# Softmax scores packed 128x256, probabilities divided before they are turned, and a new order of the attention and expert stages

## The chip, the cores and the metric

One core of one Trainium2 chip runs the whole program in float32. The metric is device time in microseconds (us). Engines: PE (TensorE, matmuls and transposes), DVE (VectorE), ACT (ScalarE), POOL (GpSimd) and SP (SyncE, which here only starts transfers). Each engine runs its own instructions in the order in which they are written; counters (semaphores) hold an engine until another has got far enough.

## The reference, cut to what matters

Four layers on x of 4 batches x 512 tokens x 256, each followed by a layer norm and a residual sum. The change touches the first two.

```
# attention: 16 heads, segments of 64 tokens, a memory carried from segment to segment
scores   = where(causal_mask, q k^T / sqrt(128), -inf)        # 64x64 per segment
att_dot  = softmax(scores) @ v
att_mem  = sigma_q @ mem / (sigma_q @ z)                      # sigma = elu + 1
delta    = v - sigma_k @ mem / (sigma_k @ z)
mem, z   = mem + sigma_k^T delta, z + sum(sigma_k)
out      = (beta att_mem + (1-beta) att_dot) @ Wo
# experts: each token has one of 8 (rows sorted by expert), and all pass a shared one
h = silu(x Wg) * (x Wu);  y = h Wd
```

The other two layers are projections, a running sum over the tokens and a linear map.

## The kernel before

**Attention.** Tokens are laid out in 4 groups g of 512 (two segments of each of the 4 batches). The code writes one body for each n from -1 to 16. Body n runs the memory chain of head n and, beside it, the projections of head n+1 and the output product of head n-1. So body -1 has only projections, scores and values (no chain), body 0 has no output product, body 15 has the chain alone with its output product, and body 16 only the end. I call them the first round, the second round, the 14 full bodies (1 to 14) and the last round.

The chain has 7 steps a head: PE reads the memories (`read_memories`, L1441), DVE makes delta (`deltas`, L620 and L626) and ACT copies what was read (`from_memory`, L1072), PE adds to the memories (`update_memories`, L1463), ACT copies them out of PSUM (`mem_copy`, L1083).

For a group of scores: PE makes 8 products of 64x64 (`scores`, L1382), DVE masks, takes the maximum and subtracts (`scores_shift`, L640 to L645), ACT takes exp into a 128x512 tile `pbd` that is block diagonal (`probs`, L1096), DVE sums the rows (`row_sums`, L656, L658), PE turns four 128x128 blocks (`turn_probs`, L1392), ACT copies them (`probs_turned`, L1037), PE multiplies by the values (`probs_values`, L1404), and DVE divides by the row sums and adds to the part from memory (`combine`, L596, L599). PE turns the sum (`turn_att`, L1414) for the output product (L1426). Values are made by `project_v` (L1359) and split by DVE (`values`, L667, L670).

Products share four PSUM banks. The tables PRODUCTS and BANKS say in which order and bank they come; PE waits before each product until its bank's last user is done (`freed`). The order on each engine is a hand-written list of calls.

**Experts.** 39 tiles of 128 rows: 6 shared ones (EARLY), 23 routed ones, 10 shared ones. For a tile PE turns the rows (L1575), makes gate and up (L1591), turns the hidden tile (L1603) and multiplies down (L1612). ACT copies the turned rows (L1203), takes silu (L1212), copies the hidden tile (L1216) and the result (L1220, L1242). DVE multiplies (`hidden`, L809) and makes the rows of shared tiles (L798). Rows of routed tiles come by DMA from DRAM, where POOL has scattered them; after the last routed tile POOL gathers the results by 16 indirect DMAs (L542). Most tiles run in loops of two.

Of the kernel before, what the change touches and what calls it, by code (L numbers as in the profile page):

```python
# [5 lines left out]
P = 128  # L6
B, S, D = 4, 512, 256
H, DK, SEG = 16, 128, 64
NSEG = S // SEG
# [24 lines left out]
PRODUCTS = [("k", 0), ("q", 0), ("aT", 3), ("q", 1), ("sc", 0), ("PV", 0), ("V", 0), ("Wo", 0), ("aT", 0), ("k", 1),  # L34
# [3 lines left out]
BANKS = [3, 0, 1, 2, 0, 3, 1, 2, 0, 3, 1, 2, 0, 3, 1, 2, 0, 3, 1, 2, 0, 3, 1, 0, 2, 3, 1, 0, 2, 3, 1, 0, 2]  # L38
# [44 lines left out]
def sandwich(nc, dram, out):  # L83
    with ExitStack() as ctx:
# [26 lines left out]
        rinv = sb("rinv", [P, 2, B, NJ])  # L111
# [29 lines left out]
        pbd = carve(B, NJ, P)  # L141
# [100 lines left out]
        rinv_ready = sem("rinv_ready")  # L242
        mem_written = sems("mem_written", 2)
# [121 lines left out]
        def _(sp):  # L365
# [50 lines left out]
            def load_rows(j, par):  # L416

                sp.wait_ge(x_turned, j + EARLY - 1)
                sp.dma_start(xrow[:, par], xs_d[ds(j * P, P), :]).then_inc(xs_loaded[par], 16)

            with sp.Fori(0, JOBS // 2) as pair:
                load_rows(pair * 2, 0)
                load_rows(pair * 2 + 1, 1)
            load_rows(JOBS - 1, 0)
# [20 lines left out]
        def _(pool):  # L445
# [6 lines left out]
            pool.memset(Y[:], 0.0).then_inc(consts, 1)  # L452
            pool.memset(pbd, 0.0).then_inc(consts, 1)
            pool.wait_ge(consts, 8)
# [3 lines left out]
            for half in range(2):  # L458
                pool.wait_ge(consts, 9 + half)
# [3 lines left out]
            pool.wait_ge(consts, 11)  # L463
            for b in range(B):
# [3 lines left out]
                                   ALU.pow).then_inc(x_rstd, 1)  # L468

# [12 lines left out]
            def body(n):  # L482
                plus_one(n, "k", 0)
                plus_one(n, "q", 0)
                plus_one(n, "q", 1)
                plus_one(n, "k", 1)
                plus_one(n, "q", 2)
# [42 lines left out]
            def store_y(j, par):  # L530
                pool.wait_ge(y_out, j + EARLY + 1)
                pool.dma_start(ys_d[ds(j * P, P), :], yj[:, par]).then_inc(y_stored[par], 16)

            with pool.Fori(0, JOBS // 2) as pair:
                store_y(pair * 2, 0)
                store_y(pair * 2 + 1, 1)
            store_y(JOBS - 1, 0)
# [14 lines left out]
        def _(dve):  # L552
# [21 lines left out]
            dve.wait_ge(consts, 11)  # L574
# [6 lines left out]
            def combine(n, g):  # L581
# [4 lines left out]
                m = (n.par + back) % 2  # L586
# [4 lines left out]
                dve.wait_ge(rinv_ready, n.count(B, g + 1 - B * back))  # L591
                w = work[n.BANK[name]]
                for jj in range(NJ):
                    if g == 0 and jj < 2:

                        ins = dve.tensor_scalar(fromm[:, 0, jj], w[:, jj * P:(jj + 1) * P], rinv[:, m, g, jj:jj + 1],  # L596
                                                None, ALU.mult)
                    else:
# [3 lines left out]
                ins.then_inc(freed[n.BANK[name]], 1)  # L602
# [46 lines left out]
            def row_sums(n, g):  # L649
# [4 lines left out]
                nth = g + 1 + B * (1 - late)  # L654
                dve.wait_ge(probs_ready, n.count(B, nth))
                dve.tensor_reduce(rowsum[:, g], pbd[:, g], AX.X, ALU.add).then_inc(sum_ready, 1)  # L656
                dve.wait_ge(sum_ready, n.count(B, nth))
                dve.reciprocal(rinv[:, n.par if late else 1 - n.par, g], rowsum[:, g]).then_inc(rinv_ready, 1)  # L658
# [29 lines left out]
            def body(n):  # L688
# [3 lines left out]
                sigmas(n, "q", 0)  # L692
                scores_shift(n, 0)
                combine(n, 0)
                row_sums(n, 3)
                sigmas(n, "k", 0)
                deltas(n, 2)
                values(n, 0)
                deltas(n, 3)
                sigmas(n, "q", 1)  # L700
                combine(n, 1)
                sigmas(n, "k", 1)
                row_sums(n, 0)
                deltas(n, 4)
                scores_shift(n, 1)
                values(n, 1)
                scores_shift(n, 2)
                deltas(n, 5)
                sigmas(n, "k", 2)
                values(n, 2)  # L710
                row_sums(n, 1)
                combine(n, 2)
                sigmas(n, "q", 2)
                deltas(n, 6)
                sigmas(n, "k", 3)
# [3 lines left out]
                row_sums(n, 2)  # L719
# [73 lines left out]
            def norm_row(u, t, par):  # L793

                if not (isinstance(u, int) and u < 2):

                    dve.wait_ge(x_turned, u - 1)
# [1001 lines left out]
```

## Time and profile before

| what | value |
|---|---|
| time, median of 3 runs | 1266.62 us (1266.46 to 1269.68) |
| profiled execution, its own time | 1274.76 us |
| its span in the trace | 1273.1 us |
| PE busy | 1188.1 us, 93% of the span |
| DVE busy | 757.3 us, 59% |
| ACT busy | 609.9 us, 48% |
| mean granted clock of TensorE | 0.972 |

Busy time is the union of an engine's instructions. A group's busy time can be less than count times mean, since matmuls overlap in the array: the pitch from one group's start to the next group's start is what a group costs PE.

### The profile page before, as it was taken

How to read it: one execution, taken by the hardware profiler on the slowest of the kernel's cores; microseconds unless marked ns; L12 is line 12 of the kernel's file. 1: busy time of each engine (PE TensorE's matmuls, PEld its weight loads, DVE VectorE, ACT ScalarE, POOL GpSimd, SP SyncE). 2: the span in 40 equal slices, each digit the busy share in tenths (PEclk: the TensorE clock that was granted, in tenths of full speed). 3: DMA queues.
4: the chain of work that ended last, by engine and by line, in shares of the span. 5: the costliest groups of instructions: out<-in, count | busy, mean ns of one | idle time of the engine just before them, and what ended most of it. 6: DMA issues, size and time to landing. Idle time of an engine off the chain costs nothing.

```text
span 1273.1 us, 21314 instructions
## 1 busy us (share of the span) xinstructions
PE 1188.1 (93%) x7444; PEld 886.6 (70%) x7445; DVE 757.3 (59%) x2122; ACT 609.9 (48%) x1479; POOL 224.8 (18%) x247
## 2 busy tenths in 40 slices
PE   5999999999999999999999999976999999987984
PEld 3677788778777887788778877866555555553543
DVE  5675765767657667586576675757501111285687
ACT  3565755756657557575575575632222222231010
POOL 4211211111112111111111111012320000521111
PEclk9999999999999999999999999986899999998998
DMA  8000000000000000000000000207611111211012
GB/s 285 13 1 14 14 1 14 13 2 14 1 14 14 1 13 14 1 14 1 13 14 1 14 1 1 67 1 285 244 55 41 41 41 33 75 42 58 1 34 66
DMA packets 44222, 50.03 MB, mean 39 GB/s; under 512 B 3448, under 2 KB 39936, under 8 KB 44000
## 3 DMA queue, kind: packets, MB, share of 16 engines
q1 hardware_dynamic: 41488, 41.57, 10.0%
q0 software_dynamic: 2640, 7.21, 1.7%
q8 instruction: 58, 0.95, 0.3%
q14 instruction: 36, 0.29, 0.1%
HBM read 36.45 MB, written 12.32 MB: 38 GB/s over the span
## 4 chain that ended last, share of the span: by engine, by line
PE 82%; DVE 8%; issue 3%; POOL 3%; ACT 2%; DMA 1%; SPq 0%; POOLq 0%; ACTq 0%; DVEq 0%
PE work L1344 18%; PE work L1426 9%; PE work L1591 9%; PE work L1359 9%; PE readp L1441 8%; PE memp L1463 6%; PE work L1404 5%; PE memp L1612 4%; PE work L1382 3%; PE work L1371 2%; PE work L1392 2%; PE work L1414 2%; PE memp L1737 1%; POOL Y L542 1%; DVE arena L739 1%
## 5 line engine op out<-in xcount | busy, mean ns | idle before, releaser
L1344 PE MATMUL work<-arena,wqkv 128*128 128x512 f32 x512 | 248.6, 610 | 1.2 <-ACT arena L1025 0.7
L479 POOL TENSOR_TENSOR arena<-arena,ones_s 128x512 f32<-128x512 f32 x128 | 132.6, 1042 | 658.8 <-ACT arena L1051 539.3
L1072 ACT ACTIVATE arena<-readp,rden 64x128 f32<-64x128 f32 x448 | 138.3, 357 | 39.7 <-DVE rden L620 35.1
L1591 PE MATMUL work<-arena 128*128 (+1 forms) x312 | 148.0, 618 | 6.6 <-ACT arena L1203 5.8
L1083 ACT COPY mem<-memp 128x258 f32<-128x258 f32 x224 | 73.0, 378 | 164.2 <-PE memp L1463 138.3
L626 DVE SCALAR_TENSOR_TENSOR delta<-readp,rden,arena 64x128 f32<-64x128 f32 x384 | 134.5, 350 | 9.6
L1344 PEld LDWEIGHTS work<-arena,wqkv 128*128 128x128 f32 x512 | 88.2, 191 | 73.6 <-issue 64.2
L1441 PEld LDWEIGHTS readp<-mem,arena 128*128 128x128 f32 x896 | 114.3, 192 | 31.2 <-issue 28.7
L620 DVE RECIPROCAL rden<-readp 128x2 f32<-128x2 f32 x224 | 38.0, 170 | 159.0 <-PE readp L1441 154.3
L809 DVE TENSOR_TENSOR arena<-arena,work 128x512 f32<-128x512 f32 x39 | 26.8, 687 | 169.8 <-ACT arena L1212 169.8
L1359 PE MATMUL work<-wqkv,arena 128*128 128x128 f32 x1024 | 124.9, 275 | 0.0
L1441 PE MATMUL readp<-mem,arena 128*128 128x129 f32 x896 | 119.6, 276 | 1.8 <-ACT mem L1083 1.8
L1426 PE MATMUL work<-arena 128*128 128x256 f32 x512 | 119.5, 392 | 0.7 <-ACT arena L1111 0.7
L1359 PEld LDWEIGHTS work<-wqkv,arena 128*128 128x128 f32 x1024 | 119.5, 192 | 0.5 <-issue 0.5
L1426 PEld LDWEIGHTS work<-arena 128*128 128x128 f32 x512 | 115.7, 306 | 1.6 <-ACT arena L1111 0.9
L1051 ACT COPY arena<-work 128x512 f32<-128x512 f32 x128 | 73.8, 590 | 81.0 <-PE work L1344 80.8
L1591 PEld LDWEIGHTS work<-arena 128*128 128x128 f32 x312 | 57.8, 195 | 73.8 <-issue 68.9
L685 DVE SCALAR_TENSOR_TENSOR arena<-arena 128x256 f32<-128x256 f32 x192 | 92.3, 509 | 7.5 <-POOL arena L479 5.7
L1212 ACT ACTIVATE arena<-work 128x512 f32<-128x512 f32 x39 | 23.3, 597 | 130.2 <-PE work L1591 130.2
L1037 ACT COPY arena<-work 128x512 f32<-128x512 f32 x128 | 74.1, 593 | 12.2 <-PE work L1371 11.3
L1463 PE MATMUL memp<-delta,arena 64*128 64x129 f32 x768 | 68.8, 297 | 8.3 <-DVE delta L626 8.3
L1058 ACT ACTIVATE arena<-work 128x512 f32<-128x512 f32 x128 | 75.9, 608 | 0.7
(165 smaller groups left out, 1660.9 us busy)
## 6 DMA issues: line engine op xcount, KB each, us to landing
arena<-in_L_ffn_w_gate_up_dram SPq DMA_DIRECT2D x8, 1024.0 KB, 14.3
arena<-in_L_ffn_w_down_dram SPq DMA_DIRECT2D x8, 512.0 KB, 12.4
arena<-rows_by_expert SPq DMA_DIRECT2D x23, 128.0 KB, 2.0
outputs_by_expert<-arena POOLq DMA_DIRECT2D x23, 128.0 KB, 2.0
arena<-in_L_attn_x_dram SPq DMA_DIRECT2D x4, 512.0 KB, 5.7
wqkv<-in_L_attn_Wq_dram SPq DMA_DIRECT2D x16, 128.0 KB, 2.3
wqkv<-in_L_attn_Wk_dram SPq DMA_DIRECT2D x16, 128.0 KB, 2.4
wqkv<-in_L_attn_Wv_dram SPq DMA_DIRECT2D x16, 128.0 KB, 2.4
```

Of the source, the lines that this page charges most:

```text
L479: pool.tensor_tensor(plus1[:, qk], raw[:, qk, g], ones_s[:].to_broadcast([P, S]), ALU.add).then_inc(plus1_done[c], 1)
L626: ins = dve.scalar_tensor_tensor(out=delta[o, p, 0:DK], in0=readp[r][k, p, 0:DK], scalar=rden[k, i % 2, b:b + 1], in1=vb[o, n.par, g, jj + ...
L685: ins = dve.scalar_tensor_tensor(out=a, in0=a, scalar=1.0, in1=x, op0=ALU.min, op1=ALU.max)
L1037: act.copy(dst, w).then_inc(freed[k], 1)
L1058: act.activation(sigma_places(1 - n.par, g, qk), like(work[k][:], qk), ACT.Exp).then_inc(freed[k], 1)
L1072: ins = act.activation(fromm[o, g % 2, jj + p], readp[r][o, p, 0:DK], ACT.Copy, scale=rden[o, i % 2, b:b + 1])
L1344: ins = pe.matmul(w[:], wqkv[:, m, qk, x], xT[:, x, g], start=(x == 0), stop=(x == DC - 1))
L1359: ins = pe.matmul(w[:, j * P:(j + 1) * P], xT[:, c, g, j * P:(j + 1) * P], wqkv[:, m, 2, c], start=(c == 0), stop=(c == DC - 1))
L1426: ins = pe.matmul(w[:, 0:D], tokens[:, c], wo[:, c], start=(c == 0), stop=(c == H - 1))
L1441: ins = pe.matmul(readp[r][:, p, 0:MEM], sqk[:, n.par, g, 2 * (jj + p) + r], mem[:, 2 * r + p, 0:MEM], start=True, stop=True)
L1463: ins = pe.matmul(memp[r][:, p, 0:MEM], skt[own(r), n.par, g, jj + p], rhs, start=(i == 0 and p == 0), stop=False, skip_group_check=True)
L1591: ins = pe.matmul(work[2 * par + half][:], xj[:, par, c * P:(c + 1) * P], wgu[:, e, c, half * F:(half + 1) * F] if isinstance(e, int) else ...
```

## The change

Scores of a group go into one 128x256 block (two 64x64 blocks side by side for a pair of segments), exp is one instruction of 128x256, a new step of DVE multiplies the probabilities by the inverse sums before PE turns them, PE turns two 128x128 blocks a group instead of four, ACT copies the halves into a block-diagonal `pt` with two copies of 64x256, and `combine` is one addition. Tiles hold batches 2t and 2t+1. PRODUCTS, BANKS and the order on every engine are new. The expert loops are written out, and PE turns the next tile's rows ahead of `down` instead of behind it; ACT copies them ahead of the result. Two memsets of POOL move behind the first norms.

```diff
-PRODUCTS = [("k", 0), ("q", 0), ("aT", 3), ("q", 1), ("sc", 0), ("PV", 0), ("V", 0), ("Wo", 0), ("aT", 0), ("k", 1),
+PRODUCTS = [("q", 0), ("k", 0), ("aT", 3), ("q", 1), ("PV", 0), ("sc", 0), ("V", 0), ("Wo", 0), ("aT", 0), ("k", 1),
...
             def turn_probs(n, g):
                 if not n.makes(("PT", g)):
                     return
-                pe.wait_ge(probs_ready, n.count(B, g + 1 + B * int(g < B - 1)))
+                pe.wait_ge(probs_scaled, n.count(B, g + 1 + B * int(g < B - 1)))
                 w, done = into(n, ("PT", g))
-                for j in range(NJ):
-                    ins = pe.transpose(w[:, j * P:(j + 1) * P], pbd[:, g, j], ident[:])
+                for i in range(2):
+                    ins = pe.transpose(w[:, i * P:(i + 1) * P], pr[:, g, i], ident[:])
...
 row_sums:
-                dve.tensor_reduce(rowsum[:, g], pbd[:, g], AX.X, ALU.add).then_inc(sum_ready, 1)
+                dve.tensor_reduce(rowsum[:, g], p, AX.X, ALU.add).then_inc(sum_ready, 1)
...
+                dve.tensor_tensor(p, p, rinv[:, g].unsqueeze(2).to_broadcast([P, NJ, SEG]),
+                                  ALU.mult).then_inc(probs_scaled, 1)
...
 combine:
-                for jj in range(NJ):
...
-                        ins = dve.scalar_tensor_tensor(out=fromm[:, g % 2, jj], in0=w[:, jj * P:(jj + 1) * P],
-                                                       scalar=rinv[:, m, g, jj:jj + 1], in1=fromm[:, g % 2, jj],
-                                                       op0=ALU.mult, op1=ALU.add)
...
+                dve.tensor_tensor(fromm[:, g % 2, both], fromm[:, g % 2, both], w[:, both],
+                                  ALU.add).then_inc(freed[n.BANK[name]], 1)
...
 probs:
-                for half in range(2):
-                    o = slice(SEG * half, SEG * half + SEG)
-                    ins = act.activation(pbd[o, g, :, SEG * half:SEG * half + SEG], sm[o, g % 2], ACT.Exp,
-                                         scale=SCALE)
+                act.activation(pr[:, g].rearrange("p i c -> p (i c)"), sm[:, g % 2].rearrange("p j c -> p (j c)"),
+                               ACT.Exp, scale=SCALE).then_inc(probs_ready, 1)
...
 probs_turned:
-                if n.makes(("PT", g)):
-                    copy_out(n, ("PT", g), pt[:, n.par if g == B - 1 else 1 - n.par, g])
...
+                for r in range(2):
+                    ins = act.copy(pt[own(r), n.par if g == B - 1 else 1 - n.par, g, :, r * SEG:(r + 1) * SEG],
+                                   work[k][own(r), 0:NJ * SEG].rearrange("p (j c) -> p j c", j=NJ))
...
             def shared_tile(n, par):
                 turn_hidden(n - 1, par)
                 gate_up(n, 1 - par, E)
+                turn_norm(n + 1, par)
                 down(n - 1, par, E)
-                turn_norm(n + 1, par)
```

Three places of the new order carry the prediction. First PE in the first round, from the first scores on. Before: L1382 is scores(0), L1359 project_v(0), then the projections k(1), q(2).

```order
L1382 MATMUL work0<-arena 64x64 [waits freed0,raw_ready_k,raw_ready_q]
L1382 MATMUL work0<-arena 64x64 x7
L1359 MATMUL work1<-wqkv,arena 128x128 x8
L1344 MATMUL work3<-arena,wqkv 128x512 [waits freed3]
L1344 MATMUL work3<-arena,wqkv 128x512
```

After (lines are 24 lower): scores(0) go to bank 2, and k(1) wants that same bank.

```order
L1361 MATMUL work2<-arena 64x64 [waits freed2,raw_ready_k,raw_ready_q]
L1361 MATMUL work2<-arena 64x64 x7
L1335 MATMUL work3<-wqkv,arena 128x128 x8
L1320 MATMUL work2<-arena,wqkv 128x512 [waits freed2]
L1320 MATMUL work2<-arena,wqkv 128x512
```

So k(1) now waits for DVE to have taken scores(0) out of bank 2. On DVE at the same place, before: sigma of q(0), the scores, sigma of k(0), then the values.

```order
L685 SCALAR_TENSOR_TENSOR arena<-arena 128x4x64 [waits plus1_done_q,freed0,beta_e]
L685 SCALAR_TENSOR_TENSOR arena<-arena 128x4x64
L640 TENSOR_TENSOR arena<-work0,mask 128x256 [waits filled0]
L643 TENSOR_REDUCE rowmax<-arena 128x4 [waits freed0]
L645 TENSOR_TENSOR arena<-arena,rowmax 128x256 [waits max_ready]
L685 SCALAR_TENSOR_TENSOR arena<-arena 128x4x128 [waits plus1_done_k,freed3]
L667 TENSOR_TENSOR arena<-work1,arena 128x4x128 [waits filled1]
L670 TENSOR_TENSOR arena<-work1,arena 128x512 [waits vb_ready]
```

After: the values first (they wait for project_v(0), bank 3), then sigma of k(0), then the scores (L633 is the first step).

```order
L664 TENSOR_TENSOR arena<-work3,arena 128x4x128 [waits filled3,beta_e]
L667 TENSOR_TENSOR arena<-work3,arena 128x512 [waits vb_ready]
L682 SCALAR_TENSOR_TENSOR arena<-arena 128x4x128 [waits plus1_done_k,freed2]
L633 TENSOR_TENSOR arena<-work2,mask 128x256 [waits filled2]
L636 TENSOR_REDUCE rowmax<-arena 128x4 [waits freed2]
L638 TENSOR_TENSOR arena<-arena,rowmax 128x256 [waits max_ready]
L650 TENSOR_REDUCE rowsum<-arena 128x4 [waits probs_ready]
L652 RECIPROCAL rinv<-rowsum 128x4 [waits sum_ready]
L654 TENSOR_TENSOR arena<-arena,rinv 128x256 [waits rinv_ready]
```

The scores' first step has moved behind three others, and the multiply L654 is new. The third place is PE in the expert stage, around the first routed tile. Before, down (L1612) stands ahead of the turn of the sorted rows (L1575, which waits for their DMA, `xs_loaded0`).

```order
L1591 MATMUL work<-arena 128x512 [waits h_ready,xj_copied]
L1591 MATMUL work<-arena 128x512 x3
L1612 MATMUL memp<-arena 128x256 [waits y_out,hT_copied]
L1612 MATMUL memp<-arena 128x256 x3
L1575 MATMUL readp<-ident,arena 128x128 [waits xj_copied,xs_loaded0]
L1575 MATMUL readp<-ident,arena 128x128
L1603 MATMUL memp<-ident,arena 128x128 [waits hT_copied,h_ready,experts_loaded]
```

After, it stands behind it (L1587 is down, L1553 the turn of the rows).

```order
L1568 MATMUL work<-arena 128x512 [waits h_ready,xj_copied]
...
L1553 MATMUL readp<-ident,arena 128x128 [waits xj_copied,xs_loaded0]
...
L1587 MATMUL memp<-arena 128x256 [waits y_out,hT_copied]
L1587 MATMUL memp<-arena 128x256 x3
```

The four matmuls of down have changed places with the two transposes, in this tile and in all others.

## Rows read from the trace of the kernel before

**Rows 1.** The page's chain by engine, and one window (length, then busy us and count)
```profile
PE 82%; DVE 8%; issue 3%; POOL 3%; ACT 2%; DMA 1%; SPq 0%; POOLq 0%; ACTq 0%; DVEq 0%
...
62.00:815.00 753.00, 751.62 (x5660) 600.84 (x5659) 513.07 (x1419) 467.74 (x1165) 121.06 (x117) 1.00 0.03 8
```

**Rows 2.** Timeline of PE in one full body: start, length, engine, line, tile
```profile
519.55 7.36 PE L1426 MATMUL work<-arena 128*128 128x256 f32 x32
...
535.82 0.60 PE L1392 MATMUL work<-ident,arena 128*128 128x128 f32 x4
536.25 1.06 PE L1441 MATMUL readp<-mem,arena 128*128 128x129 f32 x8
...
570.83 1.37 PE L1426 MATMUL work<-arena 128*128 128x256 f32 x5
```

**Rows 3.** Groups by form: busy us, mean ns of one, idle before
```profile
L626 DVE SCALAR_TENSOR_TENSOR delta<-readp,rden,arena 64x128 f32<-64x128 f32 x384 | 134.5, 350 | 9.6
L599 DVE SCALAR_TENSOR_TENSOR arena<-work,rinv,arena 128x128 f32<-128x128 f32 x224 | 63.7, 344 | 4.2 <-PE work L1404 3.5 <-ACT arena L1072 0.4
L670 DVE TENSOR_TENSOR arena<-work,arena 128x512 f32<-128x512 f32 x64 | 44.3, 692 | 2.2
L656 DVE TENSOR_REDUCE rowsum<-arena 128x4 f32<-128x512 f32 x64 | 43.4, 679 | 19.1 <-ACT arena L1096 19.1
L645 DVE TENSOR_TENSOR arena<-arena,rowmax 128x256 f32<-128x256 f32 x64 | 32.5, 508 | 2.2
L643 DVE TENSOR_REDUCE rowmax<-arena 128x4 f32<-128x256 f32 x64 | 26.9, 420 | 2.2
L1096 ACT ACTIVATE arena<-arena 64x256 f32<-64x256 f32 x128 | 53.1, 415 | 2.3
```

**Rows 4.** Timeline of PE and DVE in the first round
```profile
31.02 5.32 PE L1344 MATMUL work<-arena,wqkv 128*128 128x512 f32 x12
...
31.39 0.68 DVE L667 TENSOR_TENSOR arena<-work,arena 128x512 f32<-128x512 f32 x1
...
32.70 0.75 DVE L685 SCALAR_TENSOR_TENSOR arena<-arena 128x256 f32<-128x256 f32 x2
...
45.15 1.98 PE L1344 MATMUL work<-arena,wqkv 128*128 128x512 f32 x4 [0.24 <-ACT arena L1037]
```

**Rows 5.** PE's wait in the second round
```profile
65.83 0.72 PE L1463 MATMUL memp<-delta,arena 64*128 64x129 f32 x8 [1.38 <-DVE delta L626]
```

**Rows 6.** The end of the attention
```profile
849.68 0.62 ACT L1072 ACTIVATE arena<-readp,rden 64x128 f32<-64x128 f32 x2 [0.18 <-DVE rden L620]
...
851.18 1.13 DVE L599 SCALAR_TENSOR_TENSOR arena<-work,rinv,arena 128x128 f32<-128x128 f32 x4 [1.54 <-PE work L1404]
```

**Rows 7.** One routed tile, all engines
```profile
981.47 0.60 PE L1603 MATMUL memp<-ident,arena 128*128 128x128 f32 x4
981.72 0.38 ACT L1203 COPY arena<-readp 128x256 f32<-128x256 f32 x1
...
982.27 3.70 PE L1591 MATMUL work<-arena 128*128 x8 [0.19 <-ACT arena L1203]
...
985.80 1.89 PE L1612 MATMUL memp<-arena 128*128 x8
...
986.63 0.69 DVE L809 TENSOR_TENSOR arena<-arena,work 128x512 f32<-128x512 f32 x1 [5.58 <-ACT arena L1212]
...
987.53 0.38 PE L1575 MATMUL readp<-ident,arena 128*128 128x128 f32 x2
```

**Rows 8.** PE where the first sorted rows arrive
```profile
935.55 0.44 PE L1575 MATMUL readp<-ident,arena 128*128 128x128 f32 x2 [1.87 <-DMA arena<-rows_by_expert]
...
936.76 5.17 PE L1591 MATMUL work<-arena 128*128 x8 [0.34 <-ACT arena L1203]
```

**Rows 9.** POOL's last gather, and PE's wait behind it
```profile
1110.18 0.95 POOL L542 DMA_INDIRECT Y<-outputs_by_expert,arena  x1 [0.30 <-issue]
...
1116.78 0.44 PE L1575 MATMUL readp<-ident,arena 128*128 128x128 f32 x2 [3.80 <-DVE arena L798]
```

More of the change, by code:

```diff
@@ L418, in load_rows @@
                 sp.wait_ge(x_turned, j + EARLY - 1)
[L419 to L424, printed above, removed]
+                sp.dma_start(xrow[:, par], xs_d[j * P:(j + 1) * P, :]).then_inc(xs_loaded[par], 16)
+            for j in range(JOBS):
+                load_rows(j, j % 2)
             for p in range(NT // 2):
@@ L458, in _ @@
             for half in range(2):
[L459 removed]
+                pool.wait_ge(consts, 7 + half)
                 pool.affine_select(out=mask[SEG * half:SEG * half + SEG, :], in_=mask[SEG * half:SEG * half + SEG, :],
@@ L531, in store_y @@
                 pool.wait_ge(y_out, j + EARLY + 1)
[L532 to L537, printed above, removed]
+                pool.dma_start(ys_d[j * P:(j + 1) * P, :], yj[:, par]).then_inc(y_stored[par], 16)
+            for j in range(JOBS):
+                store_y(j, j % 2)
             pool.wait_ge(y_stored[0], 16 * ((JOBS + 1) // 2))
@@ L691, in body @@
                 deltas(n, 1)
[L692 to L695, printed above, removed]
+                values(n, 0)
                 sigmas(n, "k", 0)
                 deltas(n, 2)
-                values(n, 0)
+                combine(n, 0)
+                scores_shift(n, 0)
+                row_sums(n, 3)
+                row_sums(n, 0)
+                sigmas(n, "q", 0)
+                sigmas(n, "q", 1)
                 deltas(n, 3)
-                sigmas(n, "q", 1)
                 combine(n, 1)
+                sigmas(n, "q", 2)
+                deltas(n, 4)
                 sigmas(n, "k", 1)
-                row_sums(n, 0)
-                deltas(n, 4)
                 scores_shift(n, 1)
+                scores_shift(n, 2)
+                sigmas(n, "k", 2)
                 values(n, 1)
-                scores_shift(n, 2)
                 deltas(n, 5)
-                sigmas(n, "k", 2)
+                row_sums(n, 1)
                 values(n, 2)
-                row_sums(n, 1)
+                sigmas(n, "k", 3)
                 combine(n, 2)
-                sigmas(n, "q", 2)
+                row_sums(n, 2)
                 deltas(n, 6)
-                sigmas(n, "k", 3)
                 values(n, 3)
@@ L880, in _ @@
                     norm_row(n + 2, n + 2, n % 2)
-            with dve.Fori(0, JOBS // 2) as pair:
-                for par in range(2):
-                    hidden(pair * 2 + (EARLY + par), par)
+            for n in range(EARLY, LATE - 1):
+                hidden(n, n % 2)
             norm_row(LATE, EARLY, LATE % 2)
@@ L1199, in row_turned @@
                 act.wait_ge(x_turned, u + 1)
-                if not (isinstance(u, int) and u < 2):
+                if u >= 2:
                     act.wait_ge(x_used, u - 1)
@@ L1379, in scores @@
                 w, done = into(n, ("sc", g))
-                for i in range(NSEG):
-                    c = slice(i * SEG, (i + 1) * SEG)
-                    ins = pe.matmul(w[own(i), (i // 2) * SEG:(i // 2 + 1) * SEG], raw[:, 0, g, c], raw[:, 1, g, c],
-                                    start=True, stop=True)
+                for i in range(2):
+                    for r in range(2):
+                        for t in range(2):
+                            x = (4 * i + 2 * t + r) * SEG
+                            ins = pe.matmul(w[own(t), (2 * i + r) * SEG:(2 * i + r + 1) * SEG],
+                                            raw[:, 0, g, x:x + SEG], raw[:, 1, g, x:x + SEG], start=True, stop=True)
                 ins.then_inc(done, 1)
@@ L1570, in turn_row @@
             def turn_row(u, par):
-                if not (isinstance(u, int) and u < 2):
+                if u >= 2:
                     pe.wait_ge(xj_copied, u - 1)
@@ L1585, in gate_up @@
                 pe.wait_ge(xj_copied, n + 1)
-                if not (isinstance(n, int) and n < 2):
+                if n >= 2:
                     pe.wait_ge(h_ready, n - 1)
@@ L1598, in turn_hidden @@
                 pe.wait_ge(h_ready, n + 1)
-                if not (isinstance(n, int) and n == 0):
+                if n:
                     pe.wait_ge(hT_copied, n)
@@ L1607, in down @@
                 pe.wait_ge(hT_copied, n + 1)
-                if not (isinstance(n, int) and n == 0):
+                if n:
                     pe.wait_ge(y_out, n)
@@ L1680, in _ @@
                     turn_norm(n + 1, (n + 1) % 2)
+                down(n - 1, (n - 1) % 2, last)
+                last, this = this, later_one
             def turn_x2(p):
@@ L1700, in _ @@
                     turn_x2(t - EARLY - X2_LAG)
-                down(n - 1, (n - 1) % 2, E)
                 if t + 1 < NT:
@@ L1706, in _ @@
                     turn_norm(n + 1, (n + 1) % 2)
+                down(n - 1, (n - 1) % 2, E)
             for p in range(NT - EARLY - X2_LAG + 1, NT // 2):
```

200 lines of the change are left out of this document (86 added, 114 removed), and 6 rows, old and new, of the table PRODUCTS.

## The prediction

> **What bounds the kernel now.** I read the page's chain by engine first: 82% of the span is PE's work, so a microsecond of PE that goes is worth up to a microsecond [rows 1]. Then the windows, to see where that holds. From 62 to 815 us PE is busy for 751.6 of 753 us, while DVE has 513 and ACT 468: the full bodies of the attention run at PE's pace, and the other two follow with a third of their time free. In the experts' tiles there is a small wait in each [rows 7]. Then the timeline. One full body lasts from one output product to the next, 570.83 - 519.55 = 51.28 us, and in it four transposes cost PE the pitch 536.25 - 535.82 = 0.43 us, not the 0.60 of the row's own length [rows 2]. So it is PE's order and the places where PE waits that decide; DVE and ACT count only where they come late.
>
> **Transposes.** Two of four go, 0.215 us a group, four groups a head, 0.86 us a body. PE is gapless in the 14 full bodies, so this is 14 x 0.86 = 12.0 us, if DVE and ACT keep up. Their load changes so. DVE: `combine` was 4 x 0.344 and becomes one addition of 128x512 out of PSUM, as L670, 0.692 (-0.68); the row sum was 0.679 over 512 columns and goes over 256 (as L643, 0.420; -0.26); the new multiply is 128x256 as L645, 0.51 [rows 3]. Sum about -0.4 us a group. ACT: two exps of 0.415 become one of as many columns on 128 partitions (-0.4), one copy becomes two of the size of L1096 (about +0.25) [rows 3]. Neither is fuller than before. But there is a new chain: exp, sum, inverse, multiply, then PE. To see whether a step comes late I laid PE's groups of the new list end to end with the pitches of the old timeline, and each step of DVE and ACT behind the one ahead of it. The closest call: DVE after the fifth reading of the memories has deltas (4 x 0.350 and two inverses, 1.9 us), the sums of group 1 (1.15), the values of group 2 (2 x 0.69), a sigma (0.7) and `combine` of group 2 (0.69), which frees bank 0. That ends 42.9 us into the body, and PE wants bank 0 for the turn of group 1 at 43.5. Others have 0.3 to 0.5 us left: the last turn of keys behind the values of group 3, values of group 3 behind the exp of q(3). I find no wait. The shortest margin is an estimate from 20 steps, so a wait of up to some tenths a head is within its error; that is a rival below.
>
> **First round.** Here the new order has a price. After project_v(0) PE goes straight on with k(1) at 31.02 [rows 4]. Now k(1) wants bank 2, held by scores(0), and DVE takes these only behind the values (0.68 + 0.69, which cannot begin before project_v is done, about 31.2) and sigma of k(0) (0.75) [rows 3, 4]; the first step of the scores is some 0.45. 31.2 + 1.4 + 0.75 + 0.45 = 33.8: a wait of 2.8 us. Its cover in a full body is the output product of 7.2 us behind project_v [rows 2], which this round has not. Following the same lists to the end of the round I find further waits of 0.8 (exp of k(1)), 1.6 (values(1)), 0.4 and 0.9 us, 6.5 in all. The old round has some 1.7 of such waits by its pitches, three of them like the one at 45.15 [rows 4]. Less 0.65 for three groups of transposes: +4.15. POOL now serves the first norm before it clears the big tiles, which gives a tenth or two; I take +4.0.
>
> **Second round.** Before, PE waits 1.38 us for delta [rows 5]. Now the turn of group 0 stands behind its `combine`, and that behind values(0), sigma, and deltas(2) on DVE: 1.4 + 0.7 + 1.9 + 0.9 after project_v, 4.9, of which the reading of the memories covers 0.9, less latencies counted twice: 4.3 us of wait, again with no output product to cover. Behind it 1.1 us for the copy of the memories (ACT sits in probs(0)) and 0.4 for delta. 5.8 - 1.4 - 0.86 = +3.5.
>
> **Clock of the first rounds.** Where PE had stood still for 1.87 us, the eight matmuls of the next gate and up took a pitch of 941.77 - 936.76 = 5.0 us against 985.80 - 982.27 = 3.53 in a quiet tile [rows 7, 8]: half clock for a while, +1.5 us. After the 1.38 us of [rows 5] nothing is seen. The two new waits of 2.8 and 4.3 us can each cost 1.5; between 0 and 3.0 I take +1.6, as the second one partly falls on work that waits anyway. The Trainium skill (TensorE: Matmul & The Clock Gate, Part 1: The HAM clock gate) says that the throttled clock is the default and activity releases it; by that rule each of the two stands would be paid in full, +3.0 in place of +1.6, which speaks against this change. The trace agrees for the stand of 1.87 us and not for that of 1.38.
>
> **Last round.** It is bound by the chain. PV(3) now stands ahead of the last reading, so DVE's last `combine` waits for the copy of what was read, done at 849.68 + 0.62 = 850.3, and not till 851.18 for PV(3); it is 0.69 for 1.13 [rows 3, 6]: -1.3. Three earlier links lose a product between copy and reading (about -0.5 each), one gains 0.5: together -2.3.
>
> Attention: -12.0 + 4.0 + 3.5 + 1.6 - 2.3 = -5.2 us.
>
> **Experts, a tile.** The hidden turn is 4 transposes, 0.43 us, yet gate and up start 982.27 - 981.47 = 0.80 later: they wait for ACT's copy of the next rows, 981.72 to 982.10 [rows 7]. With the rows turned ahead of down, that copy is done under down's 1.73 us. Saved 0.37, up to 0.43 where the pitch is 0.86. New cover for the hidden tile: DVE is done with it at 986.63 + 0.69 = 987.32, and PE wants it 0.22 + 1.73 us behind 985.80, at 987.75, as before [rows 7]. 21 routed tiles lie between the two fixed arrivals: -8.0. The 6 early shared tiles give nothing: the sorted rows arrive at 935.5 by DVE's and POOL's chain, which does not hang on PE, and PE only waits longer [rows 8]. Moreover down, 1.73 us, used to be done before that wait and is now behind it; since it also hides the copy, the cost is 1.73 - 0.5 - 0.2 = +1.0. At the end of the routed tiles the same happens: PE waits 3.80 us for rows that hang on POOL's gathers [rows 9], which move with the routed tiles; down behind the wait costs 1.5 there. The 4 tiles behind it save 0.25 each, as DVE has little room: -1.0. Sum -8.0 + 1.0 + 1.5 - 1.0 = -6.5. Writing out the loops by itself: nothing, the pitch already is what the matmuls need but for the wait named. Front memsets, transfers and the last two layers: nothing, they keep their order.
>
> **Sum.** -5.2 - 6.5 = -11.7 us. The profiled execution took 1274.8, so this kernel's own would take 1263.1; the median of the runs shown lies 8.1 lower, and on it the sum is 1254.9. I predict 1255.
>
> **Rivals.**
> *Everything pays.* All 64 groups save (-13.8), all 39 tiles save 0.38 (-14.8), new waits in the first rounds are hidden: 1238. Against it: the bank table is plain, and two arrivals are fixed. 0.09.
> *Only the first rounds are misjudged*, DVE gets there sooner: -12.0 - 1.7 - 2.3 - 6.5 = -22.5, 1244. 0.13. For it: the second round's long wait rests on my reading of two lists, no row shows it.
> *Small waits in each full body*, 0.5 us x 14, since margins are 0.3 to 0.5 us: 1255 + 7 = 1262. 0.13. For it: the multiply adds a step whose like, L645, averages 0.51 us.
> *Slower.* DVE's chain between the fifth and sixth reading ends late by more than its 0.6 us margin, holding bank 0. From a wait of 1.1 us a body the kernel is slower by over 0.3%: 14 x 1.1 = 15.5. With 1.6 us: 1255 + 22 = 1277. Against it: DVE has 240 of 753 us free [rows 1]. 0.08.
> *The forecast*, 1250 to 1260: 0.57.
>
> **How the numbers follow.** A measurement of this kernel can tell about 0.3% (3.8 us) from no change, so faster means below 1262.8. Forecast, both fast rivals and a quarter of the small waits: 0.82. The rest of the small waits: 0.10. Slower 0.08. Range 1242 to 1266: it reaches to 1244 and 1262 with 2 and 4 us for the clock's bounds, and leaves out 1238 and 1277.
>
> **What the profile after would show.** Body pitch 50.4 us by the output products, PE gapless in the full bodies. Waits of 2.5 to 3 us ahead of k(1) in the first round and about 4 us ahead of the first turn of group 0 in the second, followed or not by slow matmuls. Routed tiles of 5.92 us for 6.30. Longer waits at the two arrivals, about 5 us each. I am wrong if the full bodies keep 51.3 (waits of DVE or ACT there), if the first two rounds together last no longer than before, or if the tiles show a new wait for the hidden tile.

## The result, and the profile after

| | before | changed |
|---|---|---|
| median of the runs | 1271.44 us (7 runs, 1266.46 to 1275.37) | 1263.25 us (7 runs, 1261.13 to 1263.68) |
| ratio | 1 | 0.9936, 95% from 0.9912 to 0.9961 |
| the same once more (changed_again) | 1272.28 us (11 runs) | 1263.11 us (6 runs), 0.9923, from 0.9899 to 0.9947 |
| span of the first profile | 1273.1 us | 1259.4 us |
| mean granted clock over the runs | 0.9730 (16 runs) | 0.9684 (7) and 0.9687 (6) |

The kernel is 8 to 9 us faster, where -11.7 was forecast. The predicted 1255 lies 8.2 us too low for two reasons: the three runs shown had a median of 1266.62, and with more runs that of the same kernel is 1271.44; and 3.5 us of the forecast gain are missing. The profiled executions, in which the stretches below are read, are single ones and not the medians: 1274.76 us before, 1261.13 for the changed kernel and 1265.28 for changed_again.

The table cuts the profile at points that both kernels have: first projection (L1344, now L1320), output products of body 1, 15 and 16, gate and up of tiles 0, 7, 28 and 35, end of PE's work. Starts, and differences of starts, in us.

| stretch | before | changed | changed_again | forecast | came |
|---|---|---|---|---|---|
| start to first projection | 21.17 | 26.47 | 26.45 | 0 | +5.3 |
| to Wo(1): first, second round | 88.20 | 96.40 | 97.64 | +9.1 | +8.2, +9.4 |
| to Wo(15): 14 bodies | 712.52 | 699.91 | 699.91 | -12.0 | -12.6 |
| to gate(0): last round and on | 74.21 | 69.88 | 72.56 | -2.3 | -4.3, -1.7 |
| to gate(7): early tiles, first arrival | 48.42 | 48.68 | 47.26 | +1.0 | +0.3, -1.2 |
| to gate(28): 21 routed tiles | 132.22 | 122.22 | 122.22 | -8.0 | -10.0 |
| to gate(35): second arrival | 49.23 | 50.15 | 51.03 | +1.5 | +0.9, +1.8 |
| to the end | 137.33 | 135.85 | 136.64 | -1.0 | -1.5, -0.7 |
| sum | 1263.30 | 1249.56 | 1253.71 | -11.7 | -13.7, -9.6 |

**The start.** Timelines of DVE, POOL and PE in the changed kernel. POOL's two memsets now follow its inverse deviations, and so run beside DVE's norms, not behind them:

```profile
14.56 9.21 DVE L555 TENSOR_SCALAR arena<-arena,mv,rstd 128x256 f32<-128x256 f32 x8
...
15.78 3.61 POOL L467 MEMSET arena<- 128x4096 f32 x1
19.33 3.65 POOL L468 MEMSET Y<- 128x4096 f32 x1
...
23.83 1.97 PE L1288 MATMUL work<-ident,arena 128*128 128x128 f32 x8 [5.87 <-DVE arena L555]
26.47 7.95 PE L1320 MATMUL work<-arena,wqkv 128*128 128x512 f32 x12 [0.68 <-ACT arena L1019]
```

One norm alone, from a narrower window, and the line's durations (min, median, max):

```profile
19.46 3.67 DVE L555 TENSOR_SCALAR arena<-arena,mv,rstd 128x256 f32<-128x256 f32 x1
...
L555 DVE TENSOR_SCALAR arena<-arena,mv,rstd x11: 396/406/3674, 11.8 to 23.4; 128x256 f32<-128x256 f32 x11
```

The median norm is 0.41 us; this one is 3.67, and stands under the memset of 3.65. The norm stood still for nearly all of the memset; two of the eight are that long (9.21 us for all eight, 2.84 in the kernel before).

**First and second round.** PE's waits of over 0.4 us up to the second round's:

```profile
39.64 5.42 PE L1320 MATMUL work<-arena,wqkv 128*128 128x512 f32 x12 [2.51 <-DVE arena L633]
45.50 1.98 PE L1320 MATMUL work<-arena,wqkv 128*128 128x512 f32 x4 [0.44 <-ACT arena L1052]
52.89 2.05 PE L1335 MATMUL work<-wqkv,arena 128*128 128x128 f32 x16 [1.30 <-DVE arena L667]
57.84 2.05 PE L1335 MATMUL work<-wqkv,arena 128*128 128x128 f32 x16 [0.52 <-ACT arena L1052]
61.49 0.63 PE L1347 MATMUL work<-ident,arena 128*128 128x128 f32 x4 [0.77 <-DVE arena L667]
77.92 0.66 PE L1393 MATMUL work<-ident,arena 128*128 128x128 f32 x4 [3.89 <-DVE arena L594]
...
79.16 3.58 PE L1320 MATMUL work<-arena,wqkv 128*128 128x512 f32 x4
```

These are the waits forecast as 2.8, 0.8, 1.6, 0.4, 0.9 and 4.3. The last row is four projections in 3.58 us, where the second row has 1.98: half clock behind the long wait (granted clock 0.66 from 79 to 84 us).

**A full body.** The output product starts, and the turns of groups 3 and 0 between; then the window that answers to [rows 1].

```profile
526.07 7.37 PE L1405 MATMUL work<-arena 128*128 128x256 f32 x32
...
549.48 0.38 PE L1371 MATMUL work<-ident,arena 128*128 128x128 f32 x2
549.70 1.06 PE L1420 MATMUL readp<-mem,arena 128*128 128x129 f32 x8
...
576.47 7.37 PE L1405 MATMUL work<-arena 128*128 128x256 f32 x32
...
62.00:815.00 753.00, 749.11 (x5597) 597.28 (x5596) 507.00 (x1334) 454.24 (x1180) 127.79 (x120) 1.00 0.03 9
```

A body is 576.47 - 526.07 = 50.40 us for 51.28 [rows 2], two transposes 0.22. (The 14th is shorter in both kernels, 44.72 for 45.97.) PE stands still for 3.9 of 753 us, and those are the second round's wait: the bodies stayed gapless. DVE has 507 for 513 [rows 1].

**Experts.** A routed tile, then PE at the two arrivals, which answer to [rows 7 to 9]:

```profile
982.08 3.60 PE L1568 MATMUL work<-arena 128*128 x8
985.51 0.38 PE L1553 MATMUL readp<-ident,arena 128*128 128x128 f32 x2
985.73 1.89 PE L1587 MATMUL memp<-arena 128*128 x8
987.46 0.60 PE L1579 MATMUL memp<-ident,arena 128*128 128x128 f32 x4
...
930.15 0.69 PE L1553 MATMUL readp<-ident,arena 128*128 128x128 f32 x2 [3.49 <-DMA arena<-rows_by_expert]
...
1103.32 0.69 PE L1553 MATMUL readp<-ident,arena 128*128 128x128 f32 x2 [7.06 <-DVE arena L794]
```

3.43 + 0.22 + 1.73 + 0.44 = 5.82 us, with no wait. Gate and up take 985.51 - 982.08 = 3.43 of pitch for 3.53 in [rows 7].

### The profile page after: what moved, and what is told of

It reads as the page before. It is cut to its first block, busy times and chain, and to the rows that moved or that the text cites. A ratio compares the mean times of both kernels' runs of the same rounds, so it can differ in the third digit from the quotient of the medians.

```text
span 1259.4 us, 20404 instructions
## 1 busy us (share of the span) xinstructions
PE 1165.6 (93%) x7316; PEld 873.5 (69%) x7316; DVE 751.8 (60%) x2010; ACT 589.1 (47%) x1479; POOL 229.6 (18%) x247
## 4 chain that ended last, share of the span: by engine, by line
PE 83%; DVE 9%; issue 3%; POOL 3%; DMA 1%; ACT 1%; SPq 0%; POOLq 0%; DVEq 0%; ACTq 0%
PE work L1320 18%; PE work L1335 9%; PE work L1405 9%; PE work L1568 8%; PE readp L1420 8%; PE memp L1442 6%; PE memp L1587 5%; PE work L1383 4%; PE work L1361 3%; PE work L1347 2%; PE work L1393 2%; PE memp L1702 1%; POOL Y L540 1%; PE memp L1579 1%; PE work L1371 1%
## 5 line engine op out<-in xcount | busy, mean ns | idle before, releaser
L479 POOL TENSOR_TENSOR arena<-arena,ones_s 128x512 f32<-128x512 f32 x128 | 136.1, 1068 | 651.2 <-ACT arena L1045 385.8
L1320 PE MATMUL work<-arena,wqkv 128*128 128x512 f32 x512 | 250.7, 614 | 3.6 <-DVE arena L633 2.5
L1320 PEld LDWEIGHTS work<-arena,wqkv 128*128 128x128 f32 x512 | 88.5, 192 | 77.7 <-issue 65.3
L1568 PE MATMUL work<-arena 128*128 (+1 forms) x312 | 142.3, 599 | 0.0
L682 DVE SCALAR_TENSOR_TENSOR arena<-arena 128x512 f32<-128x512 f32 (+1 forms) x192 | 104.2, 570 | 25.9 <-POOL arena L479 25.4
L664 DVE TENSOR_TENSOR arena<-work,arena 128x512 f32<-128x512 f32 x64 | 44.3, 692 | 102.8 <-PE work L1335 100.9
L1045 ACT COPY arena<-work 128x512 f32<-128x512 f32 x128 | 73.4, 586 | 67.4 <-PE work L1320 67.2
L1088 ACT ACTIVATE arena<-arena 128x256 f32<-128x256 f32 x64 | 26.7, 417 | 115.1 <-DVE arena L638 114.0
L1587 PE MATMUL memp<-arena 128*128 (+1 forms) x312 | 77.1, 392 | 0.2 <-ACT arena L1212 0.2
L1052 ACT ACTIVATE arena<-work 128x512 f32<-128x512 f32 x128 | 76.0, 610 | 0.0
```

The lines of the kernel that those rows point to most:

```text
L479: pool.tensor_tensor(plus1[:, qk], raw[:, qk, g], ones_s[:].to_broadcast([P, S]), ALU.add).then_inc(plus1_done[c], 1)
L682: ins = dve.scalar_tensor_tensor(out=a, in0=a, scalar=1.0, in1=x, op0=ALU.min, op1=ALU.max)
L1052: act.activation(sigma_places(1 - n.par, g, qk), like(work[k][:], qk), ACT.Exp).then_inc(freed[k], 1)
L1320: ins = pe.matmul(w[:], wqkv[:, m, qk, x], xT[:, x, g], start=(x == 0), stop=(x == DC - 1))
L1568: ins = pe.matmul(work[2 * par + half][:], xj[:, par, c * P:(c + 1) * P], wgu[:, e, c, half * F:(half + 1) * F] if isinstance(e, int) else ...
L1587: ins = pe.matmul(mflat[1][:, 0:D], hcol[:, par, k * P:(k + 1) * P], wdn[:, e, k] if isinstance(e, int) else wdn_flat[:, ds(e * (FC * D) + ...
```

## The experiments

Ratios are to the kernel before, run in the same round; the changed kernel has 0.9936 and 0.9923.

**a1_memsets_early.**

```
+            pool.memset(Y[:], 0.0).then_inc(consts, 1)
+            pool.memset(pt, 0.0).then_inc(consts, 1)
...
             for b in range(B):
...
-            pool.memset(pt, 0.0).then_inc(consts, 1)
-            pool.memset(Y[:], 0.0).then_inc(consts, 1)
```

> The changed kernel with its two memsets (pt and Y) back at the front of POOL's list, where the kernel before had them, beside DVE's statistics instead of beside its norms. Theory (the memsets hold up DVE's norms while both run): the eight norms take about 2.8 us again instead of 9.2, the first projection starts at about 21.2 us instead of 26.5, the span falls from 1259.4 to about 1254, 0.4% of the time. The memset of pt is 1.8 us longer than the one it replaces, so if POOL's chain to the inverse deviations were tight the start would be at 23. Rival (the late start comes from something else, the loads of x or the new copies of the turned rows): the first projection stays at 26 us, and nothing moves.

Measured: 1259.53 us, 0.9897 (0.9876 to 0.9917). First projection at 22.74. All 16 norms are short again:

```profile
L555 DVE TENSOR_SCALAR arena<-arena,mv,rstd x16: 403/406/413, 10.8 to 19.4; 128x256 f32<-128x256 f32 x16
...
9.73 2.16 POOL L466 TENSOR_TENSOR rstd<-vareps,minushalf 128x4 f32<-128x4 f32 x2
...
6.53 1.86 DVE L567 TENSOR_SCALAR vareps<-mv 128x4 f32<-128x4 f32 x1
```

3.7 us come back, not 5.3. The second row tells the rest: POOL comes to the inverse deviations at 9.73, in the kernel before at 8.16, since the memset of pt is that much longer than that of pbd, and the first projection is later by the same 1.57. In the third row the memset (4.85 to 8.36) holds up an instruction of 128x4, 0.17 us otherwise, for 1.86.

**b1_memsets_late.** The kernel before, with

```
-            pool.memset(Y[:], 0.0).then_inc(consts, 1)
-            pool.memset(pbd, 0.0).then_inc(consts, 1)
...
                                    ALU.pow).then_inc(x_rstd, 1)
+            pool.memset(pbd, 0.0).then_inc(consts, 1)
+            pool.memset(Y[:], 0.0).then_inc(consts, 1)
```

> The kernel before with only one thing of the change: its two memsets moved behind the four inverse deviations on POOL, so that they run beside DVE's norms. Theory: the norms of the last batches stretch (2.84 us for eight becomes 7 to 9), the first projection moves from 21.2 to between 24.5 and 26.5 us (the memset of the block-diagonal tile is only half as long here), and the span grows by 3.5 to 5 us with nothing else changed. Rival (the memsets are harmless, as the prediction had it): 0 or a tenth or two less.

Measured: 1277.71 us, 1.0041 (1.0027 to 1.0054); first projection at 24.91 for 21.17, +3.7. One norm is again as long as a memset:

```profile
17.90 3.67 DVE L558 TENSOR_SCALAR arena<-arena,mv,rstd 128x256 f32<-128x256 f32 x1
```

With a1 this goes both ways: the place of the memsets sets 3.7 us of the late start. The other 1.6 goes with the memset of pt, 3.61 us where that of pbd takes 1.91 at the same place (a1 has the same 1.57 at the front).

**a2_dve_first.**

```
+                combine(n, 0)
+                scores_shift(n, 0)
                 values(n, 0)
                 sigmas(n, "k", 0)
                 deltas(n, 2)
-                combine(n, 0)
-                scores_shift(n, 0)
```

> The changed kernel with one edit on DVE: in each body combine(0) and the scores of group 0 come before values(0), sigma of k(0) and deltas(2), instead of behind them. Theory of the prediction (PE waits in the first round for the scores, in the second for combine(0), because DVE has other work first): the wait of 2.51 us ahead of k(1) in the first round falls to 0.5 or less, that of 3.89 us ahead of the turn of group 0 in the second round to 1 or less, together about -5 us and -1.5 more from the half clock that followed the second. It could cost some tenths a body in the full bodies, where values(0) and deltas(2) come 1.9 us later: the output product of 7.2 us covers them, so 0 is expected. Rival (the wait just moves to the next item, values or deltas(2), since DVE is what is full in these rounds): less than 2 us are won.

Measured: 1258.16 us, 0.9892 (0.9868 to 0.9915). From first projection to Wo(1) 93.20 us for 96.40 and 97.64; the bodies stay at 699.92. The waits of 2.51 and 3.89 are gone, but the values and delta come later:

```profile
50.54 3.22 PE L1335 MATMUL work<-wqkv,arena 128*128 128x128 f32 x16 [1.76 <-DVE arena L667]
...
61.25 1.88 PE L1320 MATMUL work<-arena,wqkv 128*128 128x512 f32 x4
...
76.42 0.72 PE L1442 MATMUL memp<-delta,arena 64*128 64x129 f32 x8 [2.65 <-DVE delta L619]
```

So 3.2 to 4.4 us were won, where the theory had 6.5 with the clock. The 6.4 us of the two waits went, but 3.6 came back at DVE's next items: all waits of over 0.4 us in the two rounds are 6.6 us, 9.4 before this edit. The rival is right for that part. The half clock did not go, it moved. In the first round sixteen products behind the wait of 1.76 take 3.22 us for 2.05, and only 0.7 us is won up to the projections of the second row (61.95 in the changed kernel); in the second round the projections behind the wait take 1.98 us for 3.58, and the other 2.5 us are won there.

**a3_down_at_arrivals.**

```
-            turn_sorted(0, 0, 16)
             down(EARLY - 2, 0, E)
+            turn_sorted(0, 0, 16)
```

and the same for the turn of the first late shared tile.

> The changed kernel with down ahead of the turn of the rows at two tiles only: the one that waits for the first sorted rows, and the one that waits for the first late shared rows; ACT likewise. Theory of the prediction (down's 1.73 us was done under those waits and is now behind them): the waits of 3.49 and 7.06 us fall by 1.7, and the span by 1.0 + 1.5 = 2.5 us, from 1259.4 to 1257. Rival (the stretch behind a wait is set by the clock that the wait brings, or the arrivals move with PE): less than 1 us, since a longer busy stretch only shifts the wait.

Measured: 1260.00 us, 0.9909 (0.9889 to 0.9930). At the first arrival the wait is 1.66 and gate(7) follows the rows by 7.41 us, for 11.19 and 9.59: -2.2 to -3.8 where 1.0 was forecast (down ran at half clock there, 3.62 us for 1.89). The second half of the edit stood at the wrong tile: the long wait is five tiles later, and stayed 6.77.

**a6_down_second_wait.** The same exchange at the right tile.

```
+                if t == 10:
+                    down(n - 1, (n - 1) % 2, E)
                 if t + 1 < NT:
                     turn_norm(n + 1, (n + 1) % 2)
+                if t != 10:
-                down(n - 1, (n - 1) % 2, E)
+                    down(n - 1, (n - 1) % 2, E)
```

> The changed kernel with down ahead of the turn of the rows at one tile, the one at which PE waits 7.06 us for the rows that DVE makes behind POOL's gathers (the run a3 had moved it five tiles too early). Theory (down was done under that wait before): the wait falls from 7.06 to about 5.3 us, the start of the next tile comes 1.5 us sooner, the span is 1.5 us shorter. Rival (half clock: PE has then less to do at half clock behind the wait, so more is won): up to 2.5 us. Rival (nothing, since the rows' arrival moves too): 0.

Measured: 1262.83 us, 0.9936 (0.9917 to 0.9955). The wait is 5.33, and gate(28) to gate(35) takes 48.52 us for 50.15 and 51.03, as the theory says. In the time it can't be seen (1263.25 and 1263.11 for the changed kernel): the last layers took 99.5 us in this profile, 98.2 and 98.9 in those of the changed kernel.

**a7_residual_later.**

```
-        X2_FROM = 2
+        X2_FROM = 3
```

> The changed kernel with the work on the residual rows (sums, norms, turns of pairs) begun one tile later on DVE, PE and ACT, so that DVE makes two more tiles' rows before it waits for POOL's gathers. Theory (PE's wait of 7.06 us is DVE standing in order behind the gathers, which take 1.25 us each and are fixed by the routed tiles' end; the faster tiles reach that place 10 us sooner, the gathers do too, but the last tile's share grows): that wait falls to about 1 us; one more pair is left for the end, where a pair takes 3.5 to 4.5 us, so the net is -2 us, with less half clock. Rival (the end is bound by the chain of pairs, so what is won there is lost here): 0 to +2.

Measured: 1259.62 us, 0.9905 (0.9886 to 0.9925), some 3.6 us better by the medians; by the ratios 2 to 4 us, with intervals that overlap.

```profile
1105.61 0.44 PE L1553 MATMUL readp<-ident,arena 128*128 128x128 f32 x2 [1.25 <-DVE arena L794]
```

Gate(28) to gate(35) is 7.9 us shorter, the rest 4.3 longer. The wait was DVE standing behind POOL's gathers; 5.8 of its 7.06 us go, and about half of what the stretch gains is lost again at the end.

**a4_old_tile_order.** Loops written out as in the changed kernel, order inside a tile as before.

```
-                turn_norm(n + 1, par)
                 down(n - 1, par, E)
+                turn_norm(n + 1, par)
```

> The changed kernel with the experts' loops still written out, but with the order of the kernel before inside each tile: down ahead of the turn of the next rows on PE, the result ahead of the copied rows on ACT. The routed tiles went from 6.296 to 5.820 us, 0.48 a tile where the prediction had 0.38. Theory A (the wait for ACT's copy was the whole of it, and a start out of a wait costs a tenth more): the routed tiles are back at 6.30 us, the first 21 of them together at 132.2, and the two long waits at 1.9 and 4 us, so the span is some 7 us longer than with the new order. Theory B (the loops' branches cost a tenth a tile): the tiles take 6.20, the 21 together 130.

Measured: 1271.04 us, 1.0002 (0.9987 to 1.0016): the order inside the tiles is worth about 7.8 us by the medians and 8 to 10 by the ratios, 6.5 forecast for all the experts. The 21 routed tiles take 131.46 us:

```profile
984.64 3.69 PE L1568 MATMUL work<-arena 128*128 x8 [0.18 <-ACT arena L1199]
988.18 1.89 PE L1587 MATMUL memp<-arena 128*128 x8
...
990.90 3.69 PE L1568 MATMUL work<-arena 128*128 x8 [0.18 <-ACT arena L1199]
```

A tile is 6.26 us, 6.30 before and 5.82 in the changed kernel: 0.04 by the loops, 0.44 by the order. Of the 0.44, 0.34 is the gap ahead of gate and up (0.78 after the hidden turn's start, now 0.44), and 0.1 lies in gate and up themselves, 3.54 of pitch behind a wait and 3.43 without one. Theory A, but for 0.8 us in all.

**a5_four_transposes.**

```
+                for i in range(2):
+                    pe.transpose(w[:, (2 + i) * P:(3 + i) * P], pr[:, g, i], ident[:])
                 for i in range(2):
                     ins = pe.transpose(w[:, i * P:(i + 1) * P], pr[:, g, i], ident[:])
```

> The changed kernel with two more transposes a group whose result nobody reads, into the free half of the same bank, so that PE turns four blocks a group as before and nothing else changes. Theory (PE is gapless in the full bodies, a transpose costs its pitch of 0.108 us): body pitch 51.25 instead of 50.39, so 12.0 us in the 14 full bodies between the output products of body 1 and 15, nothing at DVE or ACT. Rival (part of the gain of the full bodies, 12.6 us measured, came from the new order or from DVE's lighter work, not from the transposes): the bodies grow by less than 0.86, and the difference to 51.27 is what the rest brought. Rival (a step of DVE or ACT sets the pace already): less than 5 us in all.

Measured: 1274.91 us, 1.0027 (1.0013 to 1.0040). Wo(1) to Wo(15) is 712.14, a body 51.27: +12.2 of the 12.6 us, so the gain of the bodies is the transposes. The first 13 are as long as before (51.27 us), and the 0.4 us that is left lies in the 14th (45.59 for 45.97).

**a8_busy_wait.**

```
+            for half in range(2):
+                for c in range(DC):
+                    pe.matmul(work[2 + half][:], xj[:, 1, c * P:(c + 1) * P], ...)
             gate_up(EARLY - 1, 1, E)
```

> The changed kernel with the gate and up products of the last tile before the first sorted rows made twice (the same numbers written again into the same banks), so that PE works through most of its wait of 3.49 us there. The work is 3.43 us longer and its result unused. Theory (the wait is fixed by the rows' arrival, and what the stand costs beside it is the half clock of the next 3.4 to 6.8 us): the wait falls to some tenths, the stretch of half clock behind it goes or shrinks to 3.4 us, and the stretch from the arrival to gate and up of the second routed tile (gate 7) falls from 11.19 by 1.5 to 3 us, though more work is done. Rival (a hidden tile that comes 3.43 us later is late for its turn): up to +1 us. Rival (half clock comes whatever PE does): no change.

Measured: 1260.08 us, 0.9908 (0.9882 to 0.9935), with more work. The rows are turned at 930.29, gate(7) starts 8.27 us later, for 11.19 and 9.59. The window around the arrival (length, busy us and count of PE, PEld, DVE, ACT, POOL, then PE's granted clock), in the changed kernel:

```profile
926.00:941.00 15.00, 11.51 (x35) 7.49 (x34) 1.37 (x2) 2.79 (x6) 0.57 (x1) 0.77 0.17 49
```

and in this one:

```profile
926.00:941.00 15.00, 15.00 (x53) 8.50 (x52) 1.38 (x2) 3.64 (x8) 0.80 (x1) 1.00 0.17 52
```

PEclk is a mean over the window: 0.77 is a mix of the two levels, 1.00 is 2.4 GHz throughout. The stand of 3.49 us cost 1.3 to 2.9 us more behind itself, in clock. The duplicated work cost nothing, as it lay under the wait.

**best, best_plus, changed_again.** best is a2, a7, the first half of a3, and for the memsets

```
+            pool.memset(Y[:], 0.0).then_inc(consts, 1)
...
+            pool.wait_ge(x_normed, B * NJ)
             pool.memset(pt, 0.0).then_inc(consts, 1)
-            pool.memset(Y[:], 0.0).then_inc(consts, 1)
```

> The changed kernel with four repairs: the memset of Y at the front of POOL's list and that of pt behind the last norm, combine and scores of group 0 ahead of the values on DVE, down ahead of the turn at the first sorted rows, the residual work one tile later. If the repairs add: first projection at 21.2 us (-5.3), first rounds -3.2, first arrival -1.5 to -3, end of the experts -3.5, together -13.5 to -15 us against the changed kernel, 1248 to 1250 us, 0.982 of the kernel before. If what is won in one place comes back as half clock in another, 1252 to 1255.

> As the run named best, but at the first sorted rows the doubled gate and up of a8 instead of down ahead of the turn. If a stand's half clock is the dearer part of it, this is 0 to 1.5 us faster than best; if not, 1.5 us slower.

> The changed kernel itself once more, to have its time with a narrower interval beside the others: 0.9936 of the kernel before was measured, between 0.9912 and 0.9961. Its seven runs had granted clocks of 0.968, 0.971 once, and those of the kernel before 0.971 to 0.976. If the change costs clock, as I now think, the mean clock again lies 0.004 to 0.005 below that of before; if that was chance, both have 0.970 to 0.973.

best has the memset of Y at the front and that of pt behind the last norm. Measured: best 1247.61 us, 0.9802 (0.9777 to 0.9827), first projection at 20.30, Wo(1) 93.47 later, waits of 1.82 and 1.27 at the arrivals. best_plus 1247.86, 0.9807 (0.9782 to 0.9832): no difference between them. The repairs add up, 15.6 us below the changed kernel. The useless work of a8 was worth no more than down ahead of the turn. changed_again repeats the low clock, 0.9687 for 0.9684 and 0.9730 before: it is the change's.

## Why the prediction was right or wrong

**The step that failed** is "Front memsets, transfers and the last two layers: nothing". I counted POOL's own time, gave it "a tenth or two", and not what the memsets do to another engine's instructions: +5.3 us, shown by b1 and a1. The Trainium skill (SBUF — State Buffer, Who interferes with whom) says that VectorE in its two-port modes, which `tensor_scalar` can enter, and GpSimd share one pair of ports that whoever comes first holds for the whole instruction, while the other "fully blocks". The trace agrees: 3.67 us for a norm under a memset of 3.65, beside a median of 0.41.

**First round**: mechanism and size right. The waits are 5.5 us for 6.5; the old ones, put at 1.7, were 0.9. It grew by 4.8 us for 4.0: waits less transposes make 4.0, and the rest is its first twelve projections, 7.95 us for 7.30 (the changed row is under The start):

```profile
21.17 7.30 PE L1344 MATMUL work<-arena,wqkv 128*128 128x512 f32 x12 [0.68 <-ACT arena L1025]
```

**Second round**: mechanism right, the sum right by luck. The long wait is 3.89 us for 4.3 (the prediction's own figures give 4.9 - 0.9 = 4.0 at most), but the 1.1 and 0.4 behind it did not come: 3.9 - 1.4 - 0.86 = 1.65 us of waits and transposes, where 3.5 was forecast. The round grew by 3.4 us (4.2 in changed_again) all the same, since the work behind the wait lost some 1.7 us (2.5) to half clock.

**Clock**: mis-sized. +1.6 was taken for two waits; the two at the arrivals, longer now as well, got none. A span times one minus its mean clock is at most what the clock costs: 34.3 us over 16 runs before, 39.8 and 39.5 after, +5.4. Some of it falls where PE waits anyway. At the first arrival a8 shows 1.3 to 2.9 us of it. The stands of 3.49, 3.89 and 7.06 us are all followed by low clock in the profile. That of 2.51 is not: its twelve products take 5.42 us. But it can be. In two of the nine profiles that have this stand, a6 and a7, the same twelve take 7.1 us, with a granted clock of 0.83 over the 10 us around:

```profile
38.62 7.12 PE L1323 MATMUL work<-arena,wqkv 128*128 128x512 f32 x12 [2.51 <-DVE arena L633]
```

So such a stand costs 0 or 1.7 us, and no run here shows what decides it. The Trainium skill (TensorE: Matmul & The Clock Gate, Part 1: The HAM clock gate) has the throttled clock as the default, which activity releases. The trace agrees for the three longer stands; the +3.0 that the prediction drew from this for the first two rounds is too much where only one of the two stands is paid, as in the changed kernel's own profiles (some 1.7 and 2.5 us).

**Transposes**: right, 12.2 us by a5 for 12.0, and no step of DVE or ACT late.

**Last round**: -2.3 forecast; from Wo(15) to the last output product it is 29.46 and 30.31 us for 31.80, so -2.3 and -1.5. The -4.3 and -1.7 of the table hold the stretch behind it and its clock as well. The four links that make up the -2.3 were not tried one by one.

**Routed tiles**: mechanism right, size -10.0 for -8.0. The gap ahead of gate and up, the term forecast, gives 21 x 0.34 = 7.1. Gate and up themselves, a tenth of a us shorter with no wait ahead of them, give 2.1, and a4 gives 0.8 to the loops; both were forecast at nothing.

**Arrivals**: down behind the first one cost more than +1.0, since it ran at half clock there (a3, a8). But the rows themselves came 2 us sooner after gate(0), 37.49 us for 39.45, which hid it. The chain that ended last (start, length) has the last scatter's way to memory at this place, before and changed:

```profile
929.62 3.39 DMA rows_by_expert<-Y,arena
...
925.61 2.41 DMA rows_by_expert<-Y,arena
```

That is 1.0 us. Behind it SyncE's own instructions take 0.37 us where its transfers run in a loop, and 0.02 where they are written out; the scatters stand 0.4 us closer together, and the first one starts 0.2 sooner. Every run with written-out loops has its first load 2.4 us behind the start of the last scatter, a4 with the old tile order too, and the two with loops have 3.8 and 3.6 (b1). So this too goes with the loops, forecast at nothing; why the scatter lands sooner stays open. At the second the forecast +1.5 holds (a6).

The terms' errors partly cancelled: +5.3 for the memsets and some us of clock against -2.0 and -0.6 in tiles and bodies, 1.9 of waits that did not come, and the sooner rows. That 1263 lies in the stated range is in part owed to this.

## What to carry to other kernels

When an instruction of POOL moves, look at what DVE does at its new place: a memset off the critical path can hold a 0.4 us instruction on it for 3.7. When a new order is laid out for the steady state, walk it through the first rounds, where its cover is missing. When a reordering removes a wait for a full engine, look for it again at that engine's next item (a2). A fixed arrival is the place for work, even useless work: what PE did there while it waited was free, and it came out of the wait at full clock (a8).

## What was not expected of the hardware

Clock makes up a part of the spread between runs that differs from kernel to kernel. Over the six runs of changed_again the spans go from 1259.0 to 1263.5 us, and span times clock only from 1220.8 to 1222.7, with the clock rounded to a thousandth (1.3 us): there nearly all of the spread is clock. Over 16 runs the kernel before has spans from 1267.6 to 1274.2 us at clocks from 0.971 to 0.976; span times clock is 1236.1 us in the mean, from 1232.6 to 1238.4, so clock explains only a part, and the rest stays open. One profiled execution can lie 5 us from its kernel's median: that of a2 took 1263.52 us at 0.967, the median is 1258.16.

One and the same stand of PE, 2.51 us at the same place, was followed by low clock in two profiles and by full clock in seven.
